# Recurrent layers: work moved between VectorE, Pool, ScalarE and TensorE

**Trace summary.** One profiled execution on the slowest core, in us unless ns is written; L12 is line 12 of the kernel. 1 busy time (PEld: TensorE's weight loads), 2 busy tenths in 40 slices (PEclk: granted clock), 3 DMA queues, 4 the chain that ended last, 5 costly groups with the idle time before them and its releaser, 6 DMA issues. The chain is left out here.

```text
span 10647.0 us, 176766 instructions
## 1 busy us (share of the span) xinstructions
PE 8403.4 (79%) x48140; PEld 4814.3 (45%) x48140; DVE 8755.2 (82%) x13441; ACT 5475.6 (51%) x8829; POOL 5097.6 (48%) x4660
## 2 busy tenths in 40 slices
PE   4569999898999995797777777776677777777499
PEld 2246666666666664563333333322233333333266
DVE  4558888888888886896988888889688888888799
ACT  1247777777777772333544445444445554445233
POOL 0000000000000000684888888888688888888587
PEclk7789999999999997898898888888898888888799
DMA  5578888888888885111111111111211222122111
GB/s 178 204 240 279 281 282 281 280 280 278 281 281 281 279 278 166 50 43 68 71 49 61 73 65 49 68 73 39 84 72 54 77 81 81 45 76 81 41 43 40
DMA packets 1218156, 1498.79 MB, mean 141 GB/s; under 512 B 101997, under 2 KB 1073277, under 8 KB 1185000
## 3 DMA queue, kind: packets, MB, share of 16 engines
q1 hardware_dynamic: 1217832, 1495.78, 42.8%
HBM read 932.33 MB, written 564.60 MB: 141 GB/s over the span
## 5 line engine op out<-in xcount | busy, mean ns | idle before, releaser
L2156 PE MATMUL mb_y_ps<-mb_g,ident 128*128 128x512 f32 x4096 | 2285.9, 672 | 738.6 <-DVE mb_g L1957 475.9
L1898 POOL TENSOR_TENSOR mb_bx<-mb_dtu,mb_bc 128x512 f32<-128x512 f32 x2048 | 2638.2, 1314 | 221.1 <-DVE mb_hs L2007 186.2
L2188 ACT ACTIVATE mb_dA<-mb_dt,mb_a_neg 128x512 f32<-128x512 f32 x2048 | 1407.6, 690 | 2420.7 <-DVE mb_hs L2007 1486.2
L1355 POOL MEMSET f_magic<- 128x1 f32 x2 | 0.2, 99 | 3817.8 <-POOLq L127 3817.8
L2156 PEld LDWEIGHTS mb_y_ps<-mb_g,ident 128*128 128x128 f32 x4096 | 812.0, 212 | 1978.3 <-DVE mb_g L1957 764.6
L966 ACT ACTIVATE at_tab<-at_e_ps 128x384 f32<-128x384 f32 x2064 | 1013.6, 491 | 945.7 <-PE at_e_ps L883 944.6
L1020 DVE TENSOR_REDUCE at_nmax<-at_s_ps 128x1 f32<-128x1024 f32 x1025 | 1255.0, 1224 | 35.2
L899 PE MATMUL at_pT_ps<-ident,at_probs 128*128 128x128 f32 x8192 | 1110.6, 279 | 138.5 <-ACT at_probs L971 127.8
L971 ACT ACTIVATE at_probs<-at_s_ps,at_nmax 128x1024 f32<-128x1024 f32 x1025 | 1141.6, 1114 | 91.7 <-DVE at_nmax L1020 71.9
L1905 POOL TENSOR_TENSOR mb_g<-mb_hs_sb,mb_bc 128x512 f32<-128x512 f32 x704 | 903.5, 1283 | 464.3 <-DVE mb_hs_sb L2007 355.4
L899 PEld LDWEIGHTS at_pT_ps<-ident,at_probs 128*128 128x128 f32 x8192 | 912.9, 141 | 407.4 <-ACT at_probs L971 383.2
(11 more groups left out here) (229 smaller groups left out, 14436.9 us busy)
## 6 DMA issues: line engine op xcount, KB each, us to landing
at_tables<-at_tab SPq DMA_DIRECT2D x2064, 192.0 KB, 3.4
at_skew<-at_tables SPq DMA_DIRECT2D x1030, 256.0 KB, 3.0
mb_bc<-mb_bc_rows SPq DMA_DIRECT2D x256, 1024.0 KB, 6.6
at_skew<-at_tables SPq DMA_DIRECT2D x773, 128.0 KB, 3.4
at_opnd<-at_q_st SPq DMA_DIRECT2D x129, 210.0 KB, 3.4
at_opnd<-at_kl_st SPq DMA_DIRECT2D x129, 210.0 KB, 3.8
at_opnd<-at_kr_st SPq DMA_DIRECT2D x129, 210.0 KB, 5.0
at_eopnd<-at_q_st SPq DMA_DIRECT2D x130, 192.0 KB, 4.2
```

What stands on the lines that cost most here:

```text
L1898: pool.tensor_tensor(bx[:, s % RINGS, :], dtu[:, c, :], bc[:, 0, n, :], ALU.mult).then_inc(s_bx, 1)
L2156: nc.tensor.matmul(y_ps[:, c % 2, :], ident[:, :], g[:, s1 % RINGS, :], start=(n == 0), stop=(n == STATE - 1)).then_inc(s_y, 1)
L2188: nc.scalar.activation(dA[:, s % DA_RING, :], dt[:, c, :], ACT.Exp, scale=a_neg[:, c, n:n + 1]).then_inc(s_dA, 1)
```

**Timings so far.**

| | before |
|---|---|
| time, median of 3 | 10667.31 us (10664.95 to 10668.15) |
| profiled execution | 10648.76 us, span 10647.0 us |
| busy PE, DVE, ACT, POOL (share of the span) | 79%, 82%, 51%, 48% |
| scan L2007 on DVE, the costliest forms | 672 x 1282 ns, 672 x 1224 ns, 352 x 1271 ns |
| bx L1898 on POOL | 2048 x 1314 ns |
| dA L2188 on ACT | 2048 x 690 ns |
| y matmul L2156 on PE | 4096 records, 672 ns mean |

**Reference program.**

```python
h = _layernorm(x, axis=-1) * (1 + ca) + sa          # ahead of layer one
for l in range(2):
    residual = x
    xc, z = split(x @ in_w.T)                        # 512 channels each
    u = silu(conv4(xc) + cb)
    dt, Bm, Cm = split(u @ xp_w.T)                   # 16, 16, 16
    dt = softplus(dt @ dt_w.T + dt_b)
    # per channel d, state n, over time t:
    #   h = exp(dt*A) * h + dt*u*B ;  y = sum_n h*C
    y = (y + u * Dskip) * silu(z)
    x = layer_norm(y @ out_w.T) * ln_w + ln_b + residual
x = x0 + ga * x
```

**Change tried.** The variance-plus-epsilon step, the power and a new shift -mean*rstd run on Pool; centring becomes a ScalarE activation with that scale and shift. The softplus rest (p1-1)-e is made from q1 = p1-1 on ScalarE and a subtraction on Pool. The skip term u*Dskip is a first matmul with a diagonal weight into the y bank; VectorE then gates directly from PSUM, and Pool's gate products go. Pool has 18 C products instead of 22, VectorE 46. Slots of the output norm move.

```diff
-AT_Y, AT_Y_POOL = (29, 38, 54, 4), (34, 43, 59, 9)
-AT_ONORM = 32
+AT_Y = (29, 38, 54, 4)
+AT_ONORM = 26
+AT_OCENTER, AT_OSCALE = 34, 37
+AT_HCENTER, AT_HSCALE = 56, 59
-TIMES_C_POOL = ... s * 22 // (IC * STATE) ...
+TIMES_C_POOL = ... s * 18 // (IC * STATE) ...
...
+                nc.vector.tensor_scalar(skip[:, c, :], ident[:, :], cols[:, 2, c:c + 1], None, ALU.mult)
...
# Pool
+            def norm_scale(t, side, done):
+                at = t.n * 2
+                pool.tensor_tensor(rstd[:, side, 0, :], mv[:, side, :, 1], eps[:, :], ALU.add).then_inc(s_norm[side], 1)
+                pool.tensor_tensor(shift[:, side, :], mv[:, side, :, 0], minus[:, :], ALU.mult)
+                pool.wait_ge(s_norm[side], at + 1)
+                pool.tensor_tensor(rstd[:, side, 1, :], rstd[:, side, 0, :], half[:, :], ALU.pow).then_inc(s_norm[side], 1)
+                pool.wait_ge(s_norm[side], at + 2)
+                pool.tensor_tensor(shift[:, side, :], shift[:, side, :], rstd[:, side, 1, :], ALU.mult).then_inc(done, 1)
-                        pool.tensor_tensor(yz[:, c, :], yz[:, c, :], sz[:, t.u, c, :], ALU.mult).then_inc(s_yz, 1)
                     def make_dtu(t, c):
-                        pool.wait_ge(s_vchain, (t.n * IC + c + 1) * 2)
+                        pool.wait_ge(s_ln, t.n * IC + c + 1)
+                        pool.tensor_tensor(e[:, :], q1[:, :], e[:, :], ALU.subtract).then_inc(s_rest, 1)
+                        pool.wait_ge(s_rest, t.n * IC + c + 1)
+                        pool.wait_ge(s_vchain, t.n * IC + c + 1)
                         pool.tensor_tensor(dt[:, c, :], v[:, :], e[:, :], ALU.subtract).then_inc(s_dt, 1)
# VectorE
+                dve.wait_ge(s_sz, t.n + 1)
-                nc.vector.scalar_tensor_tensor(yz[:, c, :], u[:, t.u, c, :], cols[:, 2, c:c + 1], y_ps[:, c % 2, :],
-                                               ALU.mult, ALU.add).then_inc(s_yc, 1)
+                nc.vector.tensor_tensor(yz[:, c, :], y_ps[:, c % 2, :], sz[:, t.u, c, :], ALU.mult).then_inc(s_yz, 1)
-                nc.vector.tensor_scalar(rstd[:, side, 0, :], mv[:, side, :, 1], EPS, None, ALU.add).then_inc(ready, 1)
-                    ins = nc.vector.tensor_scalar(out[:, i, :], x[:, i, :], mv[:, side, i, 0:1],
-                                                  rstd[:, side, 1, i:i + 1], ALU.subtract, ALU.mult)
-                step(nc.vector.scalar_tensor_tensor(e[:, :], p1[:, :], 1.0, e[:, :], ALU.subtract, ALU.subtract))
# TensorE
+                            nc.tensor.matmul(y_ps[:, c % 2, :], skip[:, c, :], u[:, t.u, c, :], start=True, stop=False)
-                                         start=(n == 0), stop=(n == STATE - 1)).then_inc(s_y, 1)
+                                         start=False, stop=(n == STATE - 1)).then_inc(s_y, 1)
# ScalarE
+                    nc.scalar.activation(q1[:, :], p1[:, :], ACT.Identity, bias=minus_one[:, :])
+                def center(x, side):
+                    for i in range(QT):
+                        ins = nc.scalar.activation(x[:, i, :], x[:, i, :], ACT.Identity, bias=shift[:, side, i:i + 1],
+                                                   scale=rstd[:, side, 1, i:i + 1])
```

More of the change, by code:

```diff
@@ L1606 @@
 DA_RING = 2
-TIMES_C_POOL = tuple(s for s in range(IC * STATE) if s * 22 // (IC * STATE) != (s + 1) * 22 // (IC * STATE))
+TIMES_C_POOL = tuple(s for s in range(IC * STATE) if s * 18 // (IC * STATE) != (s + 1) * 18 // (IC * STATE))
 POOL_LAG = 3
@@ L1634, in first_body, with mamba_weights @@
     return k.n_static == -1
-def mamba_weights(nc, name, w, layer, ident, wx, diag, wz, xpT, dtT, outT, cols, a_neg):
+def mamba_weights(nc, name, w, layer, ident, wx, diag, skip, wz, xpT, dtT, outT, cols, a_neg):
     sems = []
@@ L1705, in mamba_layer @@
         diag = sb("diag", [P, IC, TAPS, P])
+        skip = sb("skip", [P, IC, P])
         wz = sb("wz", [P, DC, INNER])
@@ L1711, in mamba_layer @@
         a_neg = sb("a_neg", [P, IC, STATE])
-        mamba_weights(nc, f"{name}_w", w, layer, ident, wx, diag, wz, xpT, dtT, outT, cols, a_neg)
+        mamba_weights(nc, f"{name}_w", w, layer, ident, wx, diag, skip, wz, xpT, dtT, outT, cols, a_neg)
         nrow = 2 if first else 1
@@ L1722, in mamba_layer @@
         half = sb("half", [P, QT])
+        eps = sb("eps", [P, QT])
+        minus = sb("minus", [P, QT])
+        shift = sb("shift", [P, 2, QT])
         spare = sb("spare", [P, 1])
-        one = sb("one", [P, 1])
+        one, minus_one = sb("one", [P, 1]), sb("minus_one", [P, 1])
         zeros = sb("zeros", [P, TAPS - 1])
@@ L1734, in mamba_layer @@
         p1 = sb("p1", [P, BANK])
+        q1 = sb("q1", [P, BANK])
         lnp = sb("lnp", [P, BANK])
@@ L1751, in mamba_layer @@
         s_src, s_xres = sem("src_loaded"), sem("xres_loaded")
-        s_hchain, s_hve, s_hrs, s_hrow, s_xin = (sem(n) for n in ("hchain", "h_vareps", "h_rstd", "h_rows", "xin_kept"))
+        s_hchain, s_hrs, s_hrow, s_xin = (sem(n) for n in ("hchain", "h_rstd", "h_rows", "xin_kept"))
         s_T, s_Tc, s_xc, s_xcc = sem("x_turned"), sem("x_turned_kept"), sem("xc"), sem("xc_kept")
@@ L1757, in mamba_layer @@
         s_dp, s_dpc, s_achain, s_ln, s_vchain, s_dt, s_dtu = (sem(n) for n in (
-            "dtproj", "dtproj_read", "act_chain", "log_done", "dve_chain", "dt_done", "dtu_done"))
+            "dtproj", "dtproj_read", "act_chain", "log_done", "log_added", "dt_done", "dtu_done"))
+        s_norm = [sem("h_norm"), sem("o_norm")]
+        s_hcen, s_ocen = sem("h_centered"), sem("o_centered")
         s_dA, s_bx, s_scan, s_g, s_y = (sem(n) for n in ("dA", "bx", "scan", "g", "y"))
@@ L1761, in mamba_layer @@
         s_z, s_zc, s_sz = sem("z"), sem("z_kept"), sem("sz_done")
-        s_yc, s_yz = sem("y_combined"), sem("y_gated")
-        s_o, s_oc, s_ochain, s_ove, s_ors = (sem(n) for n in ("out", "out_kept", "ochain", "o_vareps", "o_rstd"))
+        s_yz, s_rest = sem("y_gated"), sem("rest_done")
+        s_o, s_oc, s_ochain, s_ors = (sem(n) for n in ("out", "out_kept", "ochain", "o_rstd"))
         s_res, s_st = sem("res"), sem("stored")
-        HSTEPS = 4
-        OSTEPS = 5 if not last else 7
+        HSTEPS = 3
+        OSTEPS = 4 if not last else 6
         s_rows = s_hrow if first else s_src
@@ L1886, in _ @@
             pool.memset(zeros[:, :], 0.0).then_inc(s_set, 1)
-            pool.wait_ge(s_set, 3)
+            pool.memset(eps[:, :], EPS).then_inc(s_set, 1)
+            pool.memset(minus[:, :], -1.0).then_inc(s_set, 1)
+            pool.memset(minus_one[:, :], -1.0).then_inc(s_set, 1)
+            pool.wait_ge(s_set, 6)
+            def norm_scale(t, side, done):
[6 more added lines that the diff above has]
+                pool.tensor_tensor(shift[:, side, :], shift[:, side, :], rstd[:, side, 1, :], ALU.mult).then_inc(done, 1)
             def body(k, ahead, head, scan, tail):
@@ L1906, in body @@
                                                ALU.mult).then_inc(s_gp, 1)
-                    def gate_y(t, c):
-                        pool.wait_ge(s_sz, t.n + 1)
-                        pool.wait_ge(s_yc, t.n * IC + c + 1)
-                        pool.tensor_tensor(yz[:, c, :], yz[:, c, :], sz[:, t.u, c, :], ALU.mult).then_inc(s_yz, 1)
                     def make_dtu(t, c):
                         ge(pool, s_dA, (t.n - 1) * SLOTS + (c + 1) * STATE)
-                        pool.wait_ge(s_vchain, (t.n * IC + c + 1) * 2)
+                        pool.wait_ge(s_ln, t.n * IC + c + 1)
+                        pool.tensor_tensor(e[:, :], q1[:, :], e[:, :], ALU.subtract).then_inc(s_rest, 1)
+                        pool.wait_ge(s_rest, t.n * IC + c + 1)
+                        pool.wait_ge(s_vchain, t.n * IC + c + 1)
                         pool.tensor_tensor(dt[:, c, :], v[:, :], e[:, :], ALU.subtract).then_inc(s_dt, 1)
@@ L1919, in make_dtu @@
                         pool.tensor_tensor(dtu[:, c, :], dt[:, c, :], u[:, t.u, c, :], ALU.mult).then_inc(s_dtu, 1)
-                    if tail and s == AT_Y_POOL[3]:
-                        gate_y(k.plus(-1), IC - 1)
                     if scan and s in AT_DTK_POOL[1:]:
                         make_dtu(k, AT_DTK_POOL.index(s))
-                    if tail and s == AT_ONORM + 5:
-                        pool.wait_ge(s_ove, k.plus(-1).n + 1)
-                        pool.tensor_tensor(rstd[:, 1, 1, :], rstd[:, 1, 0, :], half[:, :], ALU.pow).then_inc(s_ors, 1)
+                    if tail and s == AT_ONORM + 3:
+                        t = k.plus(-1)
+                        pool.wait_ge(s_ochain, t.n * OSTEPS + 2)
+                        norm_scale(t, 1, s_ors)
                     if tail and s == AT_RES:
@@ L1933, in body @@
                                            ALU.add).then_inc(s_res, 1)
[L1934 to L1938, removed]
+                    if ahead and first and s == AT_LN + 3:
+                        t = k.plus(2)
+                        pool.wait_ge(s_hchain, t.n * HSTEPS + 2)
```

(79 more changed lines are left out.)

**Effect.** Run time went down by 3.8%.

The changed kernel takes 10259.36 us (median, 10254.0 to 10279.79) beside 10666.13 us for the kernel before (10658.4 to 10668.15): ratio 0.9623, 95% interval 0.9607 to 0.9640, 407 us less.

What follows compares the result with a forecast made beforehand. The prediction took a VectorE-Pool handshake as the bound, with Pool setting the pace after the change: items 9 and 8.5 us shorter, times 16 items, 280 us together, giving 10,385 us, range 10,260 to 10,520.

Steps and rivals of the forecast that it cites:

- What bounds the kernel: Recurrent layers: a handshake of VectorE and Pool, with VectorE the fuller engine, busy 1686 of 1900 us against Pool's 1580.
- VectorE's sum: VectorE's net saving per item: about 15 us in layer one and 9 in layer two, 380 us over both layers.
- Some waits were inherited: VectorE's 2.77 us variance step is mostly a wait, which the next operation may inherit; no size given.
- Pool's load: Pool's busy time per item after the change: net -5.1 us before small norm operations, about 127.5 and 123 us.
- The three small operations a norm: Three more small Pool operations per norm, estimated at 2 us, below the full tiles near 1.28 us.
- the 87%: Pool's assumed busy share of an item after the change, taken as VectorE's before; gives items of 146 and 142 us.
- Pool then sets the pace: After the change Pool, above VectorE's 123 us, limits each item: 9 and 8.5 us less, 280 us together.
- The way to a slower time: Longer ScalarE and Pool bursts starve scans, some 3 us an item net, giving 10,765 us; chance of slower 0.06.

**Why the direction was right and the size too small.**

The main cause of the 407 us: VectorE's busy time in an item (64 slots of the loop, with one scan and one bx product of Pool in each) fell from 137.0 to 123.7 us in layer one and from 131.9 to 121.9 in layer two, its waits behind Pool included, while its share of the item stayed near 89%. 13.3 x 16 + 10.0 x 16 = 373 us of VectorE, divided by 0.89, are 419 us. In the two traces the time from the first bx to the last, over both layers, is 4903.6 us before and 4485.2 after, 418 less. TensorE is no rival: VectorE's C products (the state times C, which TensorE adds up) waited for it 31.1 us in the layer-one stretch before and 28.5 after. But VectorE's load isn't all: with only the gate moved off Pool, and with only the softplus subtraction moved onto Pool, it is 135.0 us an item in layer one both times, yet the items take 152.4 and 158.7 us, with Pool at 124.5 and 133.4.

- **What bounds the kernel: right.** VectorE was called the fuller engine of a handshake with Pool. Over six variants of the change VectorE was busy 88 to 90% of the layer-one stretch in all but one (85.1% with only the softplus subtraction moved to Pool).
- **VectorE's sum: near, and in part by luck.** About 15 and 9 us an item were forecast, 380 us over both layers; measured 13.3 and 10.0, 373 us. Terms that were left out cancelled. Some waits were inherited, as the prediction feared without pricing it: the output norm's scaling rose from 1.90 to 4.64 us, the input norm's from 1.25 to 2.10. In exchange waits that remained became shorter, since Pool does less: the other softplus step, four times an item, fell from 1.32 to 0.99 us, the addition of ln_b from 1.90 to 1.29. And in layer two the softplus subtraction that left VectorE had taken 1.91 us, not the 1.33 of layer one by which it was priced.
- **Pool's load: mis-sized.** It was put at 127.5 and 123 us an item (its own terms add up to 127.9 in layer one); measured 123.1 and 122.7. The three small operations a norm, estimated at 2 us together, take 0.6, and bx, held constant in the sum, fell from 1327 to 1280 ns (64 x 0.047 = 3 us an item). Against that Pool's subtraction that makes dt rose from 1269 to 1485 ns. The 4.4 us too many in layer one, divided by the 87% that the prediction took for Pool's share, are 5 us an item or some 81 us in all, most of the 126 us by which the time was missed.
- **"Pool then sets the pace": the step that failed.** The prediction divided Pool's load by a busy share of 87%, said to be VectorE's before; the trace has 88.7 and 87.7% for VectorE there. This turned 380 us of VectorE into only 280 us of time; with the shares of the trace the same sum gives some 330. After the change both engines are busy 89% of the layer-one stretch, and with the softplus subtraction put back on VectorE, which takes 3.6 us an item off Pool's busy time, the kernel loses some 71 us (ratio to the kernel before 0.969 instead of 0.9623). A pace set by Pool alone would have made it faster.
- **Yet Pool's relief counts, by another path.** Moving only the gate off Pool won 105 us with no fewer operations on VectorE, and giving Pool 18 C products instead of 22 is worth some 86 us although VectorE takes the four over. In both, VectorE's busy time in an item of layer one fell, from 137.0 to 135.0 us and from 125.5 to 123.7, because its operations on SBUF tiles waited less behind Pool: with 22 products one softplus step takes 1.94 us, with 18 it takes 0.99. VectorE's and Pool's loads can't be added up as if each ran alone, which the prediction's sum did.
- **The way to a slower time was real, but only in part.** It was said that the longer ScalarE and Pool bursts could starve scans for more than VectorE saves. The softplus subtraction moved to Pool, alone on the kernel before, cost 63 us (10743.9 beside 10680.6). Beside the other parts of the change the same move wins some 71 us. Something of it stays in the trace: over both layers scans waited 205.7 us for ScalarE's dA after the change, 133.4 before.
- **A cause that the prediction left out: spacing.** With the norm's VectorE steps left there and only spread over other slots, Pool's power step moved with them, the kernel took 10575.5 us beside 10673.6, 98 us less; the norm part as a whole wins 175 us alone. In the kernel before the variance step took 2.77 us for four numbers a partition; spread out it takes 0.27, as Pool's power step then waits for it.

The waits show in the trace as long VectorE operations: a 128x4 step of 3.65 us began beside three Pool products and ended as the third did; a Pool product beside a VectorE addition of 128x1024 took 2.25 us instead of 1.27. VectorE's norm statistics, which read a single SBUF tile, didn't wait: 406 to 414 ns in all eight kernels. The page "SBUF — State Buffer" of the Trainium skill, section "Who interferes with whom", says that VectorE and GpSimd share a port pair as an exclusive lock, which a VectorE operation needs with two SBUF inputs or in a two-port mode, and that whichever issues first has the pair for its whole instruction while the other blocks. The trace agrees on the exclusion. How long the loser blocks is decided by the trace: here it waited through three Pool operations in a row, until Pool itself had to wait.

What stays open: how the 407 us divide among the parts. Alone they gave -175 (norm), -105 (gate) and +63 us (softplus), -217 in sum, but -309 together with Pool's C products left at 22, and no part has a fixed share.

**What to carry to other kernels.**

When Pool and VectorE both work on SBUF, count Pool's stretches without a pause as part of the price of the VectorE operations that waited here, those with two SBUF tiles as inputs and the tensor_scalar steps from SBUF to SBUF; a tiny one can cost microseconds, and moving it away may only hand the wait to the next. Relief of Pool then shortens VectorE as well, so try such moves together: a transfer that loses alone can win once the receiving engine has been relieved. Where both engines are near the same share, convert the busy time saved on the fuller one by its share of the period, and don't let the other one cap it before its load is counted from rows.

**What was not expected of the hardware.**

- A VectorE operation on SBUF operands waited through several Pool operations back to back: 128x4 in 3.65 us, 2.77 us on average, against 0.27 us where Pool's next step had to wait for it.
- Small Pool operations are cheap: 0.20 us for an add or a product of 128x4; the power takes 1.01 us on the same shape.
- Products that read the state from PSUM on VectorE stayed at 674 to 679 ns in all eight kernels, however loaded Pool was.
